# Layer 0 attention: four heads weighted at once, turned weights in banks of their own, copied in halves by ScalarE and VectorE

**Trace summary.** One profiled execution on the slowest core, in us unless ns is written; L12 is line 12 of the kernel. 1 busy time (PEld: TensorE's weight loads), 2 busy tenths in 40 slices (PEclk: granted clock), 3 DMA queues, 4 the chain that ended last, 5 costly groups with the idle time before them and its releaser, 6 DMA issues. The chain is left out here.

```text
span 2299.3 us, 44939 instructions
## 1 busy us (share of the span) xinstructions
PE 2194.2 (95%) x14656; PEld 1908.8 (83%) x14656; DVE 1536.6 (67%) x4834; ACT 1098.8 (48%) x2782; POOL 791.8 (34%) x620
## 2 busy tenths in 40 slices
PE   6899999998699999999999999999999998999998
PEld 4677766766589999999999999999999996788886
DVE  4466556665477777777877778777777886433336
ACT  4877677776144444544444444444445334223222
POOL 2444434341243443533434434434335333111011
PEclk7999999999799999999999999999999999999999
DMA  2110111111430000000100000000000000000001
GB/s 87 56 35 13 46 46 46 37 37 55 176 133 0 19 28 0 21 25 0 46 0 18 27 0 18 27 0 18 27 0 18 0 0 28 19 27 27 18 18 73
DMA packets 19847, 73.17 MB, mean 32 GB/s; under 512 B 2624, under 2 KB 3136, under 8 KB 17600
## 3 DMA queue, kind: packets, MB, share of 16 engines
q1 hardware_dynamic: 19776, 72.36, 8.9%
HBM read 55.57 MB, written 16.78 MB: 31 GB/s over the span
## 5 line engine op out<-in xcount | busy, mean ns | idle before, releaser
L1437 ACT ACTIVATE a_q_hi<-kept_rows 128x512 fp32r<-128x512 f32 x128 | 81.2, 635 | 403.4 <-POOL kept_rows L1239 401.3
L1424 ACT ACTIVATE kept_rows<-kept_rows,a_nmax 128x128 f32<-128x128 f32 (+1 forms) x512 | 227.0, 445 | 65.4 <-DVE a_nmax L1511 63.9
L24 PE MATMUL a_bank<-a_XT_hi,a_Wq_hi 128*128 (+1 forms) x896 | 253.6, 283 | 0.0
L26 PE MATMUL a_bank<-a_XT_hi,a_Wq_lo 128*128 (+1 forms) x896 | 253.6, 283 | 0.0
L25 PE MATMUL a_bank<-a_XT_lo,a_Wq_hi 128*128 (+1 forms) x896 | 253.6, 283 | 0.0
L1239 POOL TENSOR_TENSOR kept_rows<-kept_rows,a_tmp 128x512 f32<-128x512 f32 x127 | 164.6, 1296 | 191.7 <-DVE a_tmp L1531 191.7
L822 DVE CUSTOM_DVE_ANT_0 l_p<-l_bank,kept_mask 128x256 f32<-128x256 f32 (+1 forms) x512 | 151.4, 353 | 99.0 <-issue 99.0
L24 PE MATMUL a_bank<-a_Wo_hi,a_o_hi 128*128 128x512 f32 x512 | 205.5, 401 | 1.1 <-DVE a_o_lo L1489 1.1
L1637 POOL TENSOR_TENSOR a_k<-a_k,a_tmp 128x256 f32<-128x256 f32 x64 | 47.2, 738 | 451.7 <-DVE a_tmp L1531 451.7
L26 PE MATMUL a_bank<-a_Wo_hi,a_o_lo 128*128 128x512 f32 x512 | 199.8, 390 | 0.0
L25 PE MATMUL a_bank<-a_Wo_lo,a_o_hi 128*128 128x512 f32 x512 | 199.5, 390 | 0.0
(11 more groups left out here) (268 smaller groups left out, 6631.8 us busy)
## 6 DMA issues: line engine op xcount, KB each, us to landing
kept_stage<-w_attn SPq DMA_DIRECT2D x7, 1536.0 KB, 6.2
kept_stage<-w_attn SPq DMA_DIRECT2D x8, 1024.0 KB, 4.9
kept_raw<-w_ffn SPq DMA_DIRECT2D x8, 513.0 KB, 3.5
kept_rows<-xT SPq DMA_DIRECT2D x8, 512.0 KB, 5.3
l_X<-x SPq DMA_DIRECT2D x8, 512.0 KB, 3.8
x<-l_X SPq DMA_DIRECT2D x16, 256.0 KB, 2.0
x2T_hi<-kept_stage SPq DMA_DIRECT2D x8, 512.0 KB, 3.3
x2T_lo<-kept_stage SPq DMA_DIRECT2D x8, 512.0 KB, 4.1
```

Of the source, the lines that this page charges most:

```text
L24: pe.matmul(out, w[0], x[0], start=first, stop=False)
L26: return pe.matmul(out, w[1], x[0], start=False, stop=last)
L1424: act.activation(t, t, ACT.Exp, bias=nmax[:, j:j + 1], scale=-1.0, accum_out=rsum[:, j:j + 1]).then_inc(exp_done, 1)
```

**Old kernel.**

| what | value |
|---|---|
| time, median of 3 runs | 2304.22 us (2301.34 to 2307.24) |
| profiled execution, its time and its span | 2301.06 us, span 2299.3 us |
| TensorE busy, whole span | 2194.2 us (95%) |
| VectorE, ScalarE, GpSimd busy, whole span | 1536.6, 1098.8, 791.8 us |
| mean granted TensorE clock | 0.983 |
| last instruction of layer 0 on VectorE | ends at 609.0 us |
| pairs of heads in the launch | 128, of which 60 lie between 200 and 460 us |
| routing steps of one batch on VectorE | 351.89 to 357.80 us |

**Reference program.**

```python
# x: (8, 256, 512); N_REP = 4 query heads share one key/value head
xq = apply_rotary_emb((x @ Wq).reshape(b, s, 32, 16))
xk = apply_rotary_emb((x @ Wk).reshape(b, s, 8, 16))
xv = (x @ Wv).reshape(b, s, 8, 16)
scores = jnp.einsum('bhqd,bhkd->bhqk', xq, repeat(xk)) / 4
probs = softmax(where(causal, scores, -inf))
out = jnp.einsum('bhqk,bkhd->bqhd', probs, repeat(xv)).reshape(b, s, 512) @ Wo
x = layernorm(x + out)
x = layernorm(x + x @ W_base.T + b_base + routed_lora(x))   # sparsemax routing, 8 experts of rank 16
# layer 1: attention with 32 heads of 128, then a 2048-wide feed-forward
```

**Patch.**

- The four heads of a group are weighed in one go after its second pair, in place of two heads after each pair.
- Scores have banks 0 and 1, turned weights banks 2 and 3, each used by every pair. Scores wait for the masking of the pair before; turns wait for the copies of the pair before.
- ScalarE copies the turned weights of the first head of a pair, VectorE those of the second.
- Scores are issued right after the turns of a pair, ahead of the other work; VectorE masks two pairs ahead in place of one.
- GpSimd sets the values and takes the high part of the next input, both by a multiplication with a tile of ones; ScalarE no longer does.

```diff
@@ -57,7 +57,7 @@
...
-        ident_r, mhalf = sb("ident_r", [P, P], F32R), sb("mhalf", [P, 1])
+        ident_r, mhalf, one = sb("ident_r", [P, P], F32R), sb("mhalf", [P, 1]), sb("one", [P, 1])
@@ -77,7 +77,7 @@
...
-        OB, F0, F1, F2 = 4, 5, 6, 7
+        SB, TB, OB, F0, F1, F2 = 0, 2, 4, 5, 6, 7
@@ -286,18 +286,18 @@
...
             def scores(n, i):
 
-                N, st, g = NP * n + i, i % 2, i // 2
+                N, g = NP * n + i, i // 2
...
-                wait(pe, pT_done, N - 1)
+                wait(pe, masked, 4 * N)
                 for h in range(2):
                     rows_h = slice(64 * h, 64 * h + 64)
-                    pe.matmul(bank[:, 2 * st + h, 0:S], QT[rows_h, i, P:S], KT2[rows_h, g], start=True, stop=True)
+                    pe.matmul(bank[:, SB + h, 0:S], QT[rows_h, i, P:S], KT2[rows_h, g], start=True, stop=True)
                 for h in range(2):
                     rows_h = slice(64 * h, 64 * h + 64)
-                    mm = pe.matmul(bank[:, 2 * st + h, S:S + P], QT[rows_h, i, 0:P], KT2[rows_h, g, 0:P], start=True, stop=True)
+                    mm = pe.matmul(bank[:, SB + h, S:S + P], QT[rows_h, i, 0:P], KT2[rows_h, g, 0:P], start=True, stop=True)
                 mm.then_inc(s_done, 1)
...
             def turn(n, i):
@@ -305,28 +305,27 @@
...
                 wait(pe, exp_done, 4 * N + 4)
                 for h in range(2):
-                    pe.transpose(bank[:, 2 * st + h, 0:P], p[:, st, h, 2 * P:3 * P], ident[:])
-                    pe.transpose(bank[:, 2 * st + h, P:S], p[:, st, h, 0:P], ident[:])
-                for h in range(2):
-                    mm = pe.transpose(bank[:, 2 * st + h, S:S + P], p[:, st, h, P:2 * P], ident[:])
-                mm.then_inc(p_turned, 1)
+                    wait(pe, (pT0_done, pT1_done)[h], N)
+                    pe.transpose(bank[:, TB + h, 0:P], p[:, st, h, 2 * P:3 * P], ident[:])
+                    pe.transpose(bank[:, TB + h, P:S], p[:, st, h, 0:P], ident[:])
+                    pe.transpose(bank[:, TB + h, S:S + P], p[:, st, h, P:2 * P], ident[:]).then_inc(p_turned, 1)
 
             def weigh(n, i):
 
-                N, st, g = NP * n + i, i % 2, i // 2
-                wait(pe, pT_done, N + 1)
-                if i == 0:
+                if i % 2 == 0:
+                    return
+                N, g = NP * n + i, i // 2
+                wait(pe, pT0_done, N + 1)
+                wait(pe, pT1_done, N + 1)
+                if i == 1:
                     wait(pe, v_set, n + 1)
-                if i % 2 == 0:
-                    wait(pe, o_out, G * n + g)
-                for h in range(2):
-                    j = 2 * (i % 2) + h
-                    pe.matmul(bank[VC * j:VC * (j + 1), OB, 0:S], V[:, 0, g], pT[:, st, h, 0:S], start=True, stop=False)
-                for h in range(2):
-                    j = 2 * (i % 2) + h
-                    mm = pe.matmul(bank[VC * j:VC * (j + 1), OB, P:S], V[:, 1, g], pT[:, st, h, S:S + P],
+                wait(pe, o_out, G * n + g)
+                for j in range(4):
+                    pe.matmul(bank[VC * j:VC * (j + 1), OB, 0:S], V[:, 0, g], pT[:, j // 2, j % 2, 0:S], start=True, stop=False)
+                for j in range(4):
+                    mm = pe.matmul(bank[VC * j:VC * (j + 1), OB, P:S], V[:, 1, g], pT[:, j // 2, j % 2, S:S + P],
                                    start=False, stop=True)
-                mm.then_inc(pv_done, 1)
+                mm.then_inc(pv_done, 2)
 
@@ -421,6 +420,10 @@
                 m, n, first = b - 1, b + 1, isinstance(b, int) and b == 0
                 for i in range(NP):
                     turn(b, i)
+                    if i + 2 < NP:
+                        scores(b, i + 2)
+                    elif heads:
+                        scores(n, i + 2 - NP)
@@ -502,10 +505,6 @@
...
-                    if i + 2 < NP:
-                        scores(b, i + 2)
-                    elif heads:
-                        scores(n, i + 2 - NP)
@@ -589,12 +588,6 @@
...
-            def set_values(n):
-
-                wait(act, v_staged, n + 1)
-                wait(act, pv_done, NP * n)
-                act.activation(V[:, :, :, 0:HD], v32[:], ACT.Copy).then_inc(v_set, 1)
@@ -618,9 +611,9 @@
             def turned(n, i):
...
                 N, st = NP * n + i, i % 2
-                wait(act, p_turned, N + 1)
+                wait(act, p_turned, 2 * N + 1)
                 wait(act, pv_done, N - 1)
-                act.activation(pT[:, st], bank[:, 2 * st:2 * st + 2, 0:3 * P], ACT.Copy).then_inc(pT_done, 1)
+                act.activation(pT[:, st, 0], bank[:, TB, 0:3 * P], ACT.Copy).then_inc(pT0_done, 1)
@@ -672,8 +660,6 @@
...
-                    if i == 0:
-                        set_values(b)
@@ -722,8 +708,6 @@
...
-                        if heads:
-                            split_next(n)
@@ -811,15 +794,23 @@
...
                 N, st = NP * n + i, i % 2
                 wait(dve, s_done, N + 1)
+                wait(dve, p_turned, 2 * N - 2)
                 wait(dve, gate_passed, N)
                 dve.memset(gate[:, 0:1], 0.0).then_inc(gate_passed, 1)
                 for j in range(4):
                     h = j // 2
                     if j % 2 == 0:
-                        t, src, msk = p[:, st, h, 0:2 * P], bank[:, 2 * st + h, 0:S], mask[:]
+                        t, src, msk = p[:, st, h, 0:2 * P], bank[:, SB + h, 0:S], mask[:]
                     else:
-                        t, src, msk = p[:, st, h, 2 * P:], bank[:, 2 * st + h, S:S + P], mask[:, P:S]
+                        t, src, msk = p[:, st, h, 2 * P:], bank[:, SB + h, S:S + P], mask[:, P:S]
                     dve.tensor_tensor_reduce(t, src, msk, -SCALE, BIG, ALU.add, ALU.min, nmax[:, st, j:j + 1]).then_inc(masked, 1)
+
+            def turned(n, i):
+
+                N, st = NP * n + i, i % 2
+                wait(dve, p_turned, 2 * N + 2)
+                wait(dve, pv_done, N - 1)
+                dve.tensor_scalar(pT[:, st, 1], bank[:, TB + 1, 0:3 * P], 1.0, None, ALU.mult).then_inc(pT1_done, 1)
@@ -923,10 +914,11 @@
 
                 m, n, first = b - 1, b + 1, isinstance(b, int) and b == 0
                 for i in range(NP):
-                    if i + 1 < NP:
-                        mask_scores(b, i + 1)
+                    turned(b, i)
+                    if i + 2 < NP:
+                        mask_scores(b, i + 2)
                     elif heads:
-                        mask_scores(n, i + 1 - NP)
+                        mask_scores(n, i + 2 - NP)
@@ -1036,12 +1028,13 @@
...
+            mask_scores(0, 1)
@@ -1054,10 +1047,20 @@
         def _(pool):
             def split_x(n):
 
+                wait(pool, xt_in, 16 * n + 16)
+                wait(pool, q_done, 2 * n)
+                wait(pool, kv_done, n)
+                pool.tensor_tensor(xT[0][:], xT32[:], one[:].unsqueeze(2).to_broadcast([P, KT, S]), ALU.mult).then_inc(xs_hi, 1)
                 wait(pool, xs_hi, n + 1)
                 pool.tensor_tensor(xT[1][:], xT32[:], xT[0][:].bitcast(F32), ALU.subtract).then_inc(xs_lo, 1)
...
+
+            def set_values(n):
+
+                wait(pool, v_staged, n + 1)
+                wait(pool, pv_done, NP * n)
+                pool.tensor_tensor(V[:, :, :, 0:HD], v32[:], one[:].unsqueeze(2).unsqueeze(3).to_broadcast([P, TT, G, HD]), ALU.mult).then_inc(v_set, 1)
@@ -1094,6 +1097,7 @@
                 m, n, first = b - 1, b + 1, isinstance(b, int) and b == 0
                 for i in range(NP):
                     if i == 0:
+                        set_values(b)
                         if heads:
...
```

More of the change, by code:

```diff
@@ L95, in layer0 @@
             sem("qt_done"), sem("k_set"), sem("v_set"), sem("s_done"), sem("masked"))
-        exp_done, p_turned, pT_done, pv_done, ot_done = (
-            sem("exp_done"), sem("p_turned"), sem("pT_done"), sem("pv_done"), sem("ot_done"))
+        exp_done, p_turned, pT0_done, pT1_done, pv_done, ot_done = (
+            sem("exp_done"), sem("p_turned"), sem("pT0_done"), sem("pT1_done"), sem("pv_done"), sem("ot_done"))
         o_turned, rinv_done, o_out, oT_turned, oT_hi, oT_lo = (
@@ L651, in outputs_high @@
                 high(OT[0], oT_turned, 2 * m + 1 + t, oT_hi, F2, t, [(r_done, 2 * m)])
-            def split_next(n):
-                if not (isinstance(n, int) and n + 1 >= B):
-                    split_x(n + 1)
             def split_late(i):
@@ L1038, in _ @@
             wait(dve, dve_zeroed, 1)
-            wait(dve, zeroed, 2)
+            wait(dve, zeroed, 3)
             wait(dve, consts_in, 16 * 3)
@@ L1153, in _ @@
             pool.memset(mhalf[:], -0.5).then_inc(zeroed, 1)
-            wait(pool, zeroed, 2)
+            pool.memset(one[:], 1.0).then_inc(zeroed, 1)
+            wait(pool, zeroed, 3)
             pool.memset(V[:, :, :, HD:HD + 1], 1.0).then_inc(zeroed, 1)
-            wait(pool, zeroed, 3)
+            wait(pool, zeroed, 4)
             prologue(0)
```

**After the run.** Slower: a run takes 0.96% more time than it did.

The changed kernel takes 2326.78 us (median of 5 runs, 2324.87 to 2332.0), against 2307.24 us for the kernel before in the same session. The ratio is 1.0096, with a 95% interval of 1.0082 to 1.0110: slower by 1%. The forecast was 2258 us, so it missed by 69 us and in its direction. The profiled execution has a span of 2325.0 us and a mean granted clock of 0.970, where the kernel before had 2299.3 us and 0.983.

What follows compares the result with a forecast made beforehand. The prediction took TensorE to set the pace in layer 0's attention, busy 123.25 of 130 us. It summed 2304 - 50 (weighing) - 12 (scores' wait) + 16 (VectorE) = 2258 us, range 2230 to 2294.

Steps and rivals of the forecast that it cites:

- a shorter weighing of the values: Layer 0's attention, TensorE: four strips side by side remove 0.39 us per pair over 128 pairs, 50 us.
- a wait of the scores: TensorE in layer 0: the scores' wait for copied weights, about 12 us, goes as scores get banks of their own.
- more work on VectorE: Layer 0: 16 us given back for VectorE's copies in strict order and the routing steps that hold it.
- finds it more than half idle: GpSimd, busy 49.31 of 130 us, was said to have room for the work moved from ScalarE; no cost given.
- VectorE's routing steps: Said to hold VectorE for 5.9 us in each batch, in which it neither masks nor copies.
- The copy by VectorE: Half of the turned weights' copy: about 0.55 us per 384 elements, 70 us more in the layer.
- The prediction's own way to end slower: Strips not side by side, VectorE's later copies hold turns up 0.2 us per pair: 2318 us; slower given 0.09.

**Why the prediction was wrong.**

The prediction was 2258 us, 46 us below the kernel before; the changed kernel took 2326.8 us. The forecast took 50 us off for a shorter weighing of the values and 12 for a wait of the scores, and gave 16 back for more work on VectorE. The miss of 69 us falls into three parts, by runs that undo one part each: 26.5 us for the place of VectorE's loop, 18.5 us for an operation moved to GpSimd, and the 24 us by which the kernel without these two losses (2281.8 us) still lies above 2258.

**The main cause of the slower time is where VectorE's loop came to lie, not the work in it.** The added and removed instructions moved the start of the loop over batches 2 to 6 from 493 to 565 instructions into VectorE's program. Each time VectorE jumped back, it then stood about 1.9 us for its next instruction (the first gap) and about 3.8 us for one some ten instructions on (the second). It was late with the outputs that TensorE turns there, and TensorE waited 22.5 us in four batches. Three runs show it. Writing the loop out, with the same operations, gave 2300.3 us in place of 2326.8. Moving the changed kernel's loop by 72 memsets of one element, put at the start of VectorE's program, gave 2302.9 us. Moving the loop of the untouched kernel before to instruction 565 made that kernel 21 us slower, 2325.8 against 2304.5 us, which is as slow as the change. The prediction had no term for it, and nothing in the rows of before could have given its size. What could be seen ahead is that the change adds instructions to VectorE's loop and in front of it, and that TensorE turns VectorE's outputs right behind the jump.

The Trainium skill, in "Advanced Engine Details and Errata" under "ISA Cache", states a cache of 32 KB with only two lines of 256 instructions each. The second gap agrees with it. An estimate from that page: with a line's border some ten instructions behind instruction 565, a body of 366 or of 302 that starts there lies across three lines. The bodies that start at 493 (the kernel before) and at 503, 599 and 637 (other runs) lie across two, and none of these shows the second gap. The border was placed by the gap itself, and the profile shows no fetching of instructions, so this is a reading that fits and not one that is shown. Why the first gap came at 599 and 637 and not at 493 and 503 stays open.

**The work that goes to GpSimd was given no cost, as it "finds it more than half idle". It cost 11 to 18.5 us.** GpSimd had the time. But its multiplication for the high part of the next input, 1.9 us, closed the stretch in which GpSimd was still, and VectorE's routing steps were held until GpSimd's operations ended: 5.9 us became up to 8.5, and TensorE waited 19.9 us for their result. With that one operation back on ScalarE the kernel took 2315.9 us, 11 us less. With the loop written out, taking it back saved 18.5 us, from 2300.3 to 2281.8. The held steps stood in the trace of before already (an operation on 16 elements of 2.24 us, ending with GpSimd's), and the prediction took their 5.9 us for work. The Trainium skill says it in "GPSIMD Engine Reference", section "1. Specifications": GpSimd's SBUF interfaces are shared with VectorE, with contention for VectorE instructions that have two SBUF inputs or run in a two-port mode. The trace agrees for the two-input operations, whose ends lie within 0.04 us of GpSimd's.

**Weighing four heads at once was to save 50 us. That was right on TensorE's stream and wrong as a saving of time.** Four strips of 32 columns side by side take 0.79 us for two pairs of heads, where two strips took 0.78 us for one. Yet the four strips alone, in the kernel before, brought 10 us. In that run TensorE waited 19 us longer for the exponentials (25.5 us in place of 6.2): a shorter stream meets ScalarE's chain. And its busy time in the layer fell by 28.6 us and not by 50, as its granted clock there fell from 0.99 to 0.95, so about 21 us came back as slower matmuls. That the clock fell because TensorE's stream has more gaps is read from the traces: the profiled executions with four strips have a mean of 0.970 to 0.977 where the kernel before has 0.983, and the kernel before with only its loop moved, two strips and TensorE's new gaps, has 0.978. No run tests it by itself. The prediction read the term from an engine that is 95% busy, and so treated a relief of it as time.

**The scores' wait for the copied weights**, put at 12 us, went away as said. It was larger than that: 18.8 us before between 60 and 620 us, none after.

**The copy by VectorE** was sized rightly: 0.554 us each, 70.9 us in the layer, against 0.55 and 70. The prediction feared that it would hold up TensorE's turns, but no wait of TensorE's for these copies stands in the trace of the changed kernel. With ScalarE copying both halves the kernel took 2305.5 us, but that run also moved and shortened VectorE's loop, and its trace has no gap; with the copies kept and the loop written out, the time is 2300.3 us. What VectorE's fuller order did cost is another wait. TensorE stands 1.7 to 1.8 us in each of seven batches, 12 us, for normalised rows that VectorE takes up only behind its copy and a masking two pairs ahead.

So the 16 us given back for VectorE left out the loop and GpSimd, 45 us together. The 24 us that remain between 2281.8 and 2258 are read from that kernel's trace and not taken apart by runs: the slower clock, the exponentials (12.9 us of waits in place of 6.2) and the normalised rows. The prediction's own way to end slower had nearly the right time, 2318 us, by a mechanism that did not occur: it had the four strips not running side by side. That its number came near is luck.

**What to carry to other kernels.**

When a change adds or removes instructions in an engine's loop, or ahead of it, look in the trace behind each jump back for gaps in which the engine waits for nothing. If they are there, move the loop by a few dozen idle instructions or write it out before judging the change itself; here that alone was worth 24 to 26 us, more than the 21.5 us that the change brings without its two losses. Before moving work to an idle engine, ask which of its pauses another engine uses: operations of another engine that are far too long for their size and end with its operations show where. A saving on a nearly full engine should be counted only up to the slack of the chain that feeds it.

**What the runs showed of the hardware.**

- VectorE's gaps behind a jump back: in the changed kernel 1.7 to 2.1 us at the target and 3.6 to 4.1 us some ten instructions on; in the kernel before with its loop moved 1.9 to 3.2 us at the second place. They come or go with the loop's place: a loop of 302 instructions had no such loss at instruction 493, and with its loop at 565 the kernel was 21 us slower.
- VectorE operations on 16 elements with two SBUF inputs stretch from 0.17 to 2.25 us while GpSimd runs a `tensor_tensor` of 1024 elements, and end with it. One-input `tensor_scalar` operations from SBUF to SBUF stretched too: 2.24 us for 16 elements, and 1.0 to 1.2 us in place of 0.54 for 512. A `max8` of 8 elements under GpSimd's work kept its 0.17 us, and so did the copies from a PSUM bank (0.554 us for 384 elements).
- A weighing in four strips of 32 columns (eight instructions, 0.79 us) takes the time of one in two strips (four instructions, 0.78 us).
- After TensorE stood for 5.57 us, its turns took 0.42 us in place of 0.27, at the lower clock level, and matmuls of 512 columns 0.63 us in place of 0.39, until about 333 us; the granted clock was 0.50 from 327 to 333 us.
